# Eight gather buffers, one run of expert pairs and piece parts on DVE between two attentions of a language-model tower

### Which function is being tuned?

```python
h = h + _L0_attn_ref(_layernorm(h), ...)       # attention 0
h = h + _L0_ffn_ref(_layernorm(h), ...)        # 8 experts, top 2, and a shared expert
h = h + _L1_attn_ref(_layernorm(h), ...)       # attention 1
h = h + _L1_ffn_ref(_layernorm(h), ...)        # 32 experts, top 4

def moe_forward(x, ...):                        # inside _L0_ffn_ref
    ...
    routed_in = (xf[token_ids] * scores_sorted[:, None])
    h = square(relu(grouped_mm(routed_in, w_up)))        # bfloat16, hidden 352
    routed_out = grouped_mm(h, w_down)
    hs = square(relu(xf @ shared_w_up.T))                # float32
    shared_out = hs @ shared_w_down.T
    return combined.reshape(-1, 2, dim).sum(axis=1) + shared_out

def _L1_attn_ref(x, ...):
    q = x @ wq_lat @ wq_heads
    k = x @ wk_lat @ wk_heads
    v = x @ wv_lat @ wv_heads
    ...                                                  # causal softmax attention, 16 heads
```

### What was edited?

The list of steps is reordered: the second batch's normalization stands ahead of the shared expert's first two chunks, which come before the pairs; the 24 pairs of both batches are one run; the combines of batch 1 stand between the steps of the first latent chunk, and the second chunk's columns and latents ahead of the norm of batch 1. There are eight gather buffers in place of four, and all gathers stand ahead of the pieces on GpSimd. The shared expert's hidden rows have two buffers, the second in a part of `ks`, one row of which GpSimd sets to -1 again afterwards. The middle part of a piece is copied by DVE in place of ScalarE.

```diff
-def pair_steps(b, q):
+def pair_steps(qq):
...
+    out = [("pt", *divmod(qq + 2, NQ0))] if qq + 2 < B * NQ0 else []
+    if 0 <= qq + 1 < B * NQ0:
+        out += [("pu", *divmod(qq + 1, NQ0), part) for part in range(2)]
+    return out + ([("pd", *divmod(qq, NQ0))] if qq >= 0 else [])
...
-    for i in range(4):
-        out += [("pc", 4 * c + i), ("pm", 4 * c + i)]
-    return out + [("vv", c, 0), ("vv", c, 1)]
+    return [("ytr", c, k) for k in range(KD)] + [("lat", c, 0), ("lat", c, 1)] + \
+        [("pc", 4 * c + i) for i in range(4)] + [("vv", c, 0), ("vv", c, 1)]
...
+    norms, columns = [x for x in p1[at[3]:] if x[0] == "xnorm"], [x for x in p1[at[3]:] if x[0] != "xnorm"]
...
-    out += [("xrow", 0)] + p1[at[2]:at[3]] + shared_steps(0) + p1[at[3]:]
-    for q in range(-2, NQ0):
-        out += pair_steps(0, q)
-        if -1 <= q < 2:
-            out += r1[:4] if q < 0 else r1[4:6] if q < 1 else r1[6:] + [("xrow", 1)]
-    out += shared_steps(1)
-    for q in range(-2, NQ0):
-        out += pair_steps(1, q)
-        if q >= 3 and q - 3 < 8:
-            out.append(("comb", 0, q - 3))
-    out += norm_steps(0) + shared_steps(2) + shared_steps(3) + latent_steps(0)
-    tail = latent_steps(1)
+    out += [("xrow", 0)] + p1[at[2]:at[3]] + norms + shared[0][:up] + shared[1][:up] + shared[0][up:]
+    out += columns + shared[1][up:]
+    for qq in range(-2, B * NQ0):
+        out += pair_steps(qq)
+        if qq == -2:
+            out += r1[:5]
+        elif qq == -1:
+            out += r1[5:] + [("xrow", 1)]
+        elif 0 <= qq - NQ0 - 3 < 8:
+            out.append(("comb", 0, qq - NQ0 - 3))
+    out += norm_steps(0) + shared[2][:up] + shared[3][:up] + lat[0][:2] + shared[2][up:] + lat[0][2:4] + shared[3][up:]
     for t in range(8):
-        out += [("comb", 1, t)] + tail[2 * t:2 * t + 2]
-    return out + norm_steps(1) + latent_steps(2) + latent_steps(3)
+        out += lat[0][t + 4:t + 5] + [("comb", 1, t)]
+    out += lat[0][12:] + lat[1][:4] + norm_steps(1) + lat[1][4:]
+    return out + lat[2] + lat[3]
...
             def load_pair0(b, q):
                 qq = NQ0 * b + q
+                if q == 0:
+                    sp.wait_ge(sc0_out[b], 16 * NROW)
...
-                if t >= 4:
-                    pool.wait_ge(comb0, t - 3)
+                if t >= 8:
+                    pool.wait_ge(comb0, t - 7)
...
-            for t in range(12):
+            for t in range(NT):
                 gather0(t)
             pool.wait_ge(w_l1, 16 * 11)
-            for q in range(4):
+            for q in range(16):
                 third_part(NPC0 + q, QW)
-            gather0(12)
-            gather0(13)
...
+                if q == 3:
+                    pool.wait_ge(mx_mm[0], STEPS[0].where[("sdn", NQ - 1, 1)][0] + 1)
+                    pool.wait_ge(pc_3, NPC0 + 4)
+                    nc.gpsimd.memset(ks[QROWS:QROWS + 1, 2, :, :], -1.0).then_inc(ones_in, 1)
+                    pool.wait_ge(ones_in, 3)
+                elif q == 7:
+                    batch_bias(0)
+                elif q == 11:
                     batch_bias(1)
...
                     nc.vector.tensor_tensor(rem[:, a, :], qf[:, a, :], parts[:, a, 0, :], ALU.subtract).then_inc(pc_r, 1)
+                    dve.wait_ge(pc_r, q + 1)
+                    nc.vector.tensor_copy(parts[:, a, 1, :], rem[:, a, :]).then_inc(pc_12, 1)
...
-                def middle_part(q):
-                    a = (NPC0 + q) % NPS
-                    act.wait_ge(pc_r, q + 1)
-                    nc.scalar.activation(parts[:, a, 1, :], rem[:, a, :], ACT.Copy).then_inc(pc_12, 1)
```

More of the change, by code:

```diff
@@ L136, in shared_steps @@
     return [("sup", c, m) for m in range(len(HCH))] + [("sdn", c, half) for half in range(2)]
-def pair_steps(b, q):
[L141 to L144, removed]
+def pair_steps(qq):
[3 more added lines that the diff above has]
+    return out + ([("pd", *divmod(qq, NQ0))] if qq >= 0 else [])
 def latent_steps(c):
-    out = [("ytr", c, k) for k in range(KD)] + [("lat", c, 0), ("lat", c, 1)]
-    for i in range(4):
-        out += [("pc", 4 * c + i), ("pm", 4 * c + i)]
-    return out + [("vv", c, 0), ("vv", c, 1)]
+    return [("ytr", c, k) for k in range(KD)] + [("lat", c, 0), ("lat", c, 1)] + \
+        [("pc", 4 * c + i) for i in range(4)] + [("vv", c, 0), ("vv", c, 1)]
 def norm_steps(b):
@@ L164, in middle @@
     at = [p1.index(x) for x in (("xpr", 1, 0, 0), ("xstat", 1, 0, 0), ("xstat", 1, 1, 0), ("xnorm", 1, 0, 0))]
+    norms, columns = [x for x in p1[at[3]:] if x[0] == "xnorm"], [x for x in p1[at[3]:] if x[0] != "xnorm"]
     r0, r1 = route_steps(0), route_steps(1)
+    shared, lat = [shared_steps(c) for c in range(NQ)], [latent_steps(c) for c in range(NQ)]
+    up = len(HCH)
     out = [("left",)] + p1[:at[0]] + r0[:4] + p1[at[0]:at[1]] + r0[4:5] + p1[at[1]:at[2]] + r0[5:]
-    out += [("xrow", 0)] + p1[at[2]:at[3]] + shared_steps(0) + p1[at[3]:]
-    for q in range(-2, NQ0):
-        out += pair_steps(0, q)
-        if -1 <= q < 2:
-            out += r1[:4] if q < 0 else r1[4:6] if q < 1 else r1[6:] + [("xrow", 1)]
-    out += shared_steps(1)
-    for q in range(-2, NQ0):
-        out += pair_steps(1, q)
-        if q >= 3 and q - 3 < 8:
-            out.append(("comb", 0, q - 3))
-    out += norm_steps(0) + shared_steps(2) + shared_steps(3) + latent_steps(0)
-    tail = latent_steps(1)
+    out += [("xrow", 0)] + p1[at[2]:at[3]] + norms + shared[0][:up] + shared[1][:up] + shared[0][up:]
[9 more added lines that the diff above has]
+    out += norm_steps(0) + shared[2][:up] + shared[3][:up] + lat[0][:2] + shared[2][up:] + lat[0][2:4] + shared[3][up:]
     for t in range(8):
-        out += [("comb", 1, t)] + tail[2 * t:2 * t + 2]
-    return out + norm_steps(1) + latent_steps(2) + latent_steps(3)
+        out += lat[0][t + 4:t + 5] + [("comb", 1, t)]
+    out += lat[0][12:] + lat[1][:4] + norm_steps(1) + lat[1][4:]
+    return out + lat[2] + lat[3]
 def weave(seq, at, gap, steps):
@@ L277, in lm_tower @@
         shd_sb = arena[:, 6592:7360].rearrange("p (m d) -> p m d", m=3)
-        hs = arena[:, 7360:8896].rearrange("p (m t) -> p m t", m=3)
+        hs = [arena[:, 7360:8896].rearrange("p (m t) -> p m t", m=3),
+              ks[:, 2, :, :].rearrange("p h t -> p (h t)").bitcast(F32)[:, 0:1536].rearrange("p (m t) -> p m t", m=3)]
         xrow = arena[:, 8896:10944].bitcast(BF16).rearrange("p (j d) -> p j d", j=NROW)
@@ L286, in lm_tower @@
         xg0 = oN_flat[:, 0:1024].bitcast(BF16).rearrange("p (a i d) -> p a i d", a=NXG, i=2)
-        yg0 = oN_flat[:, 1024:2048].bitcast(BF16).rearrange("p (a k d) -> p a k d", a=4, k=TOP0)
-        y0 = oN_flat[:, 2048:2816].bitcast(BF16).rearrange("p (a i d) -> p a i d", a=NY, i=2)
+        yg0 = oN_flat[:, 1792:3840].bitcast(BF16).rearrange("p (a k d) -> p a k d", a=8, k=TOP0)
+        y0 = oN_flat[:, 1024:1792].bitcast(BF16).rearrange("p (a i d) -> p a i d", a=NY, i=2)
         xgT = tail[:, 0:1024].rearrange("p (a i k t) -> p a i k t", a=2, i=2, k=KD)
@@ L413, in lm_tower @@
         pc_mm, pc_f, pc_12, pc_3 = sem("piece_mm"), sem("piece_f"), sem("piece_12"), sem("piece_3")
-        pc_r, v_half = sem("piece_rest"), sem("values_half")
+        pc_r = sem("piece_rest")
         pc_out = [sem(f"piece_out{a}") for a in range(NPS)]
@@ L437, in lm_tower @@
         y0_in, w0_in, y0_out = sem("pair0_result"), sem("pair0_weights"), [sem(f"pair0_stored{a}") for a in range(NY)]
-        yg0_in, comb0 = [sem(f"token0_results{a}") for a in range(4)], sem("tokens0_combined")
+        yg_in, comb0 = [sem(f"token_results{a}") for a in range(8)], sem("tokens0_combined")
         sc_out = [sem(f"rows_scattered{g}") for g in range(len(GROUPS))]
@@ L443, in lm_tower @@
         y_out = [sem(f"pair_stored{a}") for a in range(NY)]
-        yg_in = [sem(f"token_results{a}") for a in range(NYG)]
         combined, late = sem("tokens_combined"), sem("route_consts")
@@ L599, in _ @@
             sp.wait_ge(mx_free[0][bank], n)
[L600 to L607, removed]
+            for qq in range(NXG):
+                load_pair0(0, qq)
+            for qq in range(B * NQ0):
+                if qq + NXG < B * NQ0:
+                    load_pair0(*divmod(qq + NXG, NQ0))
+                store_pair0(*divmod(qq, NQ0))
             def q1(i):
@@ L801, in gather0 @@
                         pool.wait_ge(y0_out[a], 16 * len(range(a, NQ0 * (b + 1), NY)))
-                if t >= 4:
-                    pool.wait_ge(comb0, t - 3)
+                if t >= 8:
+                    pool.wait_ge(comb0, t - 7)
                 for k in range(TOP0):
                     nc.gpsimd.indirect_dma_start(
-                        yg0[:, t % 4, k, :], None, ys0_d[b],
+                        yg0[:, t % 8, k, :], None, ys0_d[b],
                         bass.IndirectOffsetOnAxis(posu[:, t, k:k + 1].bitcast(U32), 0))\
-                      .then_inc(yg0_in[t % 4], 16)
+                      .then_inc(yg_in[t % 8], 16)
             def batch_bias(b):
```

(21 more changed lines are left out.)

### What did one profiled run look like?

One profiled execution on the slowest core, in us unless ns is written; L12 is line 12 of the kernel. 1 busy time (PEld: TensorE's weight loads), 2 busy tenths in 40 slices (PEclk: granted clock), 3 DMA queues, 4 the chain that ended last, 5 costly groups with the idle time before them and its releaser, 6 DMA issues. The chain is left out here.

```text
span 1082.2 us, 15926 instructions
## 1 busy us (share of the span) xinstructions
PE 858.5 (79%) x5260; PEld 504.2 (47%) x5260; DVE 639.5 (59%) x1629; ACT 514.4 (48%) x805; POOL 361.8 (33%) x436
## 2 busy tenths in 40 slices
PE   4768989999896776772769999999987569998810
PEld 2424433333474555441334444444353558997700
DVE  2486477777344647537278888888734543445623
ACT  1231246677623647332423666666664236665500
POOL 7572600000006362325321222222213766045155
PEclk9988879999978799986767999999988879999955
DMA  4113854331431233115714666666400979789653
GB/s 139 21 59 55 168 99 63 54 57 23 124 139 45 81 115 99 35 64 114 134 59 59 137 141 143 133 127 128 113 1 25 399 246 306 244 284 279 214 159 103
DMA packets 133104, 134.90 MB, mean 125 GB/s; under 512 B 13936, under 2 KB 116512, under 8 KB 131872
## 3 DMA queue, kind: packets, MB, share of 16 engines
q1 hardware_dynamic: 123920, 107.66, 39.7%
q0 software_dynamic: 9104, 26.23, 8.3%
HBM read 73.92 MB, written 65.82 MB: 129 GB/s over the span
## 5 line engine op out<-in xcount | busy, mean ns | idle before, releaser
L1313 ACT ACTIVATE arena<-ps 128x1024 f32<-128x1024 f32 (+5 forms) x288 | 240.7, 881 | 180.8 <-PE ps L1604 179.4
L1643 PE MATMUL ps<-ks,arena 96*128 96x307 bf16 (+4 forms) x640 | 187.3, 341 | 13.1 <-DVEq L1231 7.1
L1604 PE MATMUL ps<-arena,ks 97*128 97x512 bf16 (+5 forms) x576 | 153.4, 351 | 2.9 <-DMA arena<-mT 2.6
L912 DVE TENSOR_REDUCE mA<-ps 128x1 f32<-128x512 f32 (+3 forms) x216 | 135.0, 664 | 22.3 <-PE ps L1648 13.6
L1621 PE MATMUL ps<-arena 128*32 128x512 f32 (+5 forms) x1152 | 136.1, 544 | 1.8 <-ACT arena L1313 0.6
L1643 PEld LDWEIGHTS ps<-ks,arena 96*128 96x128 bf16 x640 | 57.7, 99 | 141.6 <-issue 48.5
L912 DVE TENSOR_REDUCE mbf<-ps 128x1 bf16<-128x307 f32 x256 | 103.4, 470 | 20.5 <-PE ps L1643 19.9
L1243 DVE COPY tail<-wbig 128x512 f32 x128 | 56.3, 440 | 82.1 <-issue 48.1
L853 POOL DMA_INDIRECT oN<-sorted_y,wk_sb x64 | 61.8, 966 | 96.7 <-DMA sorted_y<-tail 66.9
L735 POOL TENSOR_TENSOR post<-eps 128x1 f32<-128x1 f32 x64 | 12.3, 193 | 214.2 <-ACT arena L1313 214.2
L1559 PE MATMUL ps<-tail 128*128 128x128 f32 x512 | 69.7, 280 | 9.1 <-ACT tail L1495 5.5
(11 more groups left out here) (220 smaller groups left out, 1426.8 us busy)
## 6 DMA issues: line engine op xcount, KB each, us to landing
ks<-sorted_x SPq DMA_DIRECT2D x64, 256.0 KB, 3.8
sorted_y<-tail SPq DMA_DIRECT2D x64, 256.0 KB, 3.1
sorted_x<-wk_sb SPq DMA_DIRECT2D x10, 1280.0 KB, 8.9
arena<-q_parts SPq DMA_DIRECT2D x96, 128.0 KB, 5.1
wbig<-in_e_w SPq DMA_DIRECT2D x8, 1024.0 KB, 16.7
q_parts<-arena SPq DMA_DIRECT2D x16, 384.0 KB, 2.5
ks<-k_parts SPq DMA_DIRECT2D x48, 128.0 KB, 7.8
sorted_x<-wk_sb SPq DMA_DIRECT2D x2, 1792.0 KB, 11.7
```

The lines of the kernel that those rows point to most:

```text
L912: nc.vector.tensor_reduce(o, ps[:, bank, 0:per * w].rearrange("p (j k) -> p j k", j=per), AX.X, ALU.max).then_inc(free[bank], 1)
L1313: nc.scalar.activation(pT[0:n, g % 2, 2 * pair:2 * pair + 2, 0:w], ps[0:n, 2 * pair:2 * pair + 2, 0:w], ACT.Exp).then_inc(p_in[layer], 1)
L1604: mm = pe.matmul(ps[0:n, 2 * pair + j, 0:w], ks[0:QROWS + 1, a, hd, c * chunk:c * chunk + n], qs[0:QROWS + 1, a, hd, qh * QW + q0:qh * QW ...
L1643: mm = pe.matmul(ps[:, bank, j * w:(j + 1) * w], qs[0:QROWS, a, hd + j, qt * P:(qt + 1) * P], ks[0:QROWS, a, hd + j, k0:k0 + w], start=(j ...
```

### What were the times without the change?

| what | before |
|---|---|
| median of three runs | 1084.32 us |
| profiled execution: time, span | 1083.98 us, 1082.2 us |
| TensorE, weight loads, DVE busy | 858.5, 504.2, 639.5 us |
| ScalarE, GpSimd busy | 514.4, 361.8 us |
| granted TensorE clock, mean | 0.889 |
| chain that ended last | PE 33%, POOL 6%, DVE 3%, issue 3% |

### What did the forecast say?

The prediction took a chain of waits between the attentions, with no engine full, as the bound. Its terms, minus 8, minus 11 and minus 10, summed to minus 29 us: 1084 to 1055 us, range 1039 to 1071.

### What happened to the run time?

New time over old: 0.9716, so faster.

The changed kernel took 1056.26 us (median of four runs, 1048.53 to 1060.76); the kernel before, in the same set, 1087.89 us. The ratio is 0.9716, with a 95% interval of 0.9665 to 0.9768: 2.3 to 3.4% faster. Ratios are of fast runs; one of the four runs with the middle copy back on ScalarE, 1067.54 us, was slow and stands only in that kernel's median.

A forecast was written before the change was run, and what follows sets the result against it.

The forecast's parts named there:

- The pairs: Expert pairs between the attentions: in one run, pair 12 starts near 395, not 403 us, ending near 429: minus 8 us.
- From the last pair to the end of piece 7: Stretch after the pairs, up to GpSimd's third part of piece 7: 55 us in place of 66, minus 11.
- 28 us of TensorE: Part of the 55 us between last pair and piece 7: TensorE's work, counted at 28 us.
- 7 us of norm: Part of the same 55 us: the second norm, on ScalarE ahead of pieces 4 to 7, 7 us.
- the combines and copies: Part of the same 55 us: DVE's combines and copies, counted at 14 us.
- pieces 4 to 7: Part of the same 55 us: these pieces, behind the second norm, counted at 6 us.
- The predicted pace of 1.5 to 1.8 us a piece: Pieces handed between engines: with the middle copy on DVE, about 1.5 to 1.8 us each in place of 2.45.
- gathers that no longer wait: Between last pair and piece 7: gathers no longer wait for combines or pieces; no size of its own.
- From piece 7 to attention 1: Last stretch before attention 1: loads start earlier, stores queue behind them; 39 us in place of 49, minus 10.
- The 21 us: Part of the 39 us before attention 1: first loads keep the queue from 505.8 to 527.2 us, counted as 21.
- The slower outcome: Pair 12's load holds up stores and DVE becomes the bound: stage ends 12 us later, 1096 us; chance of slower 0.04.
- The load of pair 12: In that slower case, this waiting load holds up the stores behind it in the queue; no size of its own.

### Why was the prediction right in its sum, and where its steps missed?

The prediction said minus 29 us, to 1055 us; the stretch between the attentions became 28.7 us shorter, 241.5 to 212.9 us, and the kernel took 1056.3 us. The main cause is that the chain of waits ahead of attention 1 is shorter in two places: the expert pairs end about 9 us earlier as one run, and from the last pair to attention 1 it takes 95.0 us and not 114.9, as the last combine, and with it the norm of batch 1, comes 43.0 us after the last pair and not 70.8. Of the 19.9 us between 114.9 and 95.0 the new order behind the pairs carries 5.3 by itself; the rest is not taken apart by any run. Of what that frees, the order of SyncE's queue, in which the first loads of attention 1 stand ahead of four stores, keeps about 9 us from the end. That the sum came out to the microsecond is luck in part: its three terms missed by 0.9, 3.2 and 2.1 us, and the misses cancel.

The pairs (predicted minus 8): the last pair came 126.6 us after the stretch's start before and 117.8 after, minus 8.9. With the pairs of the two batches run apart again, and all else as changed, it came at 125.5 us and the kernel took 1070.1 us in place of 1056.3 (0.985 of the kernel before and not 0.972). Right in its mechanism; in five variants of the changed kernel that keep the one run the last pair came at 114.8 to 115.7 us, so the term is worth 8 to 12 us.

From the last pair to the end of piece 7 (predicted 66 to 55, minus 11): 65.8 to 58.0, minus 7.8. This is the term that was mis-sized most. Of its parts, 28 us of TensorE was right (DVE took the first piece 27.0 us after the last pair) and 7 us of norm too (478.1 to 485.1 us), but the combines and copies took 16.0 us, not 14, and pieces 4 to 7 8.1 us, not 6. Both are seen in DVE's instructions that run beside GpSimd's: four of the combines' adds took 1.26 us or more in place of 0.42. The predicted pace of 1.5 to 1.8 us a piece was missed: it is 1.90, for the same copy takes 0.43 us alone and 1.26 us when GpSimd works on the third part of the piece before. In DVE's timeline of the changed kernel, pieces 4 to 6, subtraction and copy:

```profile
485.13 0.68 DVE L1102 TENSOR_TENSOR arena<-arena 128x512 f32<-128x512 f32 x1
485.85 0.43 DVE L1104 CAST arena<-arena 128x512 bf16<-128x512 f32 x1
486.19 0.68 DVE L1102 TENSOR_TENSOR arena<-arena 128x512 f32<-128x512 f32 x1
486.91 1.26 DVE L1104 CAST arena<-arena 128x512 bf16<-128x512 f32 x1
488.09 0.68 DVE L1102 TENSOR_TENSOR arena<-arena 128x512 f32<-128x512 f32 x1
488.80 1.26 DVE L1104 CAST arena<-arena 128x512 bf16<-128x512 f32 x1
```

The same term also gave credit to parts that carry little by themselves: gathers that no longer wait, a shorter piece, and combines beside the first latents. With four gather buffers in place of eight, the way from the last pair to attention 1 was 98.2 us, and with the middle copy back on ScalarE 98.9, against 95.0; 1.3 and 3.1 us of that are transfers in SyncE's queue that were slower in those profiles, which leaves 1.9 and 0.7. With the steps behind the pairs put back in their old order TensorE waited 18.91 us for the normalized rows again, but the way was only 5.3 us longer, 100.3 us, and the kernel took 1062.9 us, 0.978 of the kernel before.

The reason is that the later of two chains decides. Before, the norm chain did, from the last combine of batch 1 over its norm to the last pieces: attention 1 began 44.1 us behind the last combine, and ScalarE waited for no store. After, the queue chain does, from piece 7 over the first loads and the stores behind them. An undone part that makes the norm chain longer is hidden until that chain is longer than the queue chain. So the parts' worths, taken one by one, do not add up to the 19.9 us gained behind the last pair. With the old order 14.6 us of these stayed: the last combine came at 62.1 us, 8.7 earlier than before, and attention 1 began 38.2 us behind it and not 44.1. Which of the gathers' place on GpSimd, the eight buffers and the copy on DVE brings the 8.7 us stays open, as none was undone together with the order.

From piece 7 to attention 1 (predicted 49 to 39, minus 10): 49.1 to 37.0, minus 12.1, and by the mechanism that was told: the first loads start earlier, the stores of pieces 8 to 11 queue behind them, and ScalarE waits 13.92 us with the next four. Its parts were 2.7 us to the first load (predicted 4), 23.7 for loads and stores (21 and 3) and 10.6 for the last pieces (11). The 21 us were misread, though: they were taken from the issue of the next store in the kernel before, at 527.24 us, but that store waited for piece 8, whose third part ended at 527.22 us, and not for the loads. In GpSimd's timeline of the kernel before:

```profile
526.06 1.16 POOL L708 TENSOR_TENSOR arena<-arena 128x512 bf16<-128x512 f32 x1 [18.15 <-ACT arena L1410]
```

That the loads themselves took about as long is luck. With half of the loads moved behind those stores, ScalarE's wait was 4.66 us, the way from the last pair to attention 1 9.1 us shorter, the stretch 201.0 us and the kernel 1042.3 us, 0.963 of the kernel before and not 0.972. So the queue was not only in the way, it set the end. From the last combine to attention 1 it took 42.9 us then, with the wait of 4.66 us for a store still in it, and 52.4, with no such wait, when the middle copy was back on ScalarE as well: only there is the copy's move seen to be worth about 9 us, in one profile each, while the timed runs of these two kernels can't be told apart.

The Trainium skill, "DMA: Bandwidth & Descriptors", section "Queues, rings and completion order", says that each DMA engine consumes the descriptors of one ring in order. ScalarE's wait of 13.92 us, and of 4.66 us with the order changed, fits that.

The slower outcome that the prediction named, DVE as the bound and 1096 us, did not come. DVE's busy time in the stretch grew only from 128.5 to 140.2 us of 212.9. The load of pair 12 did wait for the scatter, and SyncE issued it at 395.68 us, but TensorE then waited only 1.99 us for its rows, and 1.80 us at a later pair.

### What carries over to other kernels?

Where several parts are changed at once, write down the chains that meet at the next stage and take each one's length alone; a part's worth is what it takes from the chain that ends last, so undoing it alone can show next to nothing (0.7 us for the copy here), and the same undone part can cost more once the other chain is out of the way (9 us by the profiles here). After taking a wait away, look at what the freed engine waits for next, and at what stands ahead of it in an in-order queue: four stores behind twelve loads that weren't urgent cost about 9 us here. Before work is moved to DVE, look at what GpSimd does at that moment.

### What did the runs show of the hardware?

DVE and GpSimd held each other up instruction by instruction. In the changed kernel's GpSimd timeline the third parts of pieces 4 to 6 took 1.48 to 1.53 us beside DVE's subtractions and copies, that of piece 7 1.15 us beside a DVE copy out of `ps`. In its DVE timeline the first combine's two adds, of the same shape, took 0.42 and 1.27 us, the second beside GpSimd's third part, which took 1.21 us:

```profile
463.26 0.42 DVE L1094 TENSOR_TENSOR h<-oN,h 128x256 f32<-128x256 bf16 x1
463.71 1.27 DVE L1095 TENSOR_TENSOR h<-oN,h 128x256 f32<-128x256 bf16 x1
```

```profile
463.49 1.21 POOL L709 TENSOR_TENSOR arena<-arena 128x512 bf16<-128x512 f32 x1 [3.30 <-issue]
```

With four gather buffers GpSimd ran four third parts back to back, 4.48 us, and one add of DVE's took 5.23 us: it got no turn between them. The Trainium skill, "SBUF — State Buffer", section "Who interferes with whom", says that a DVE instruction with two SBUF inputs contends with a GpSimd instruction that reads SBUF, and that the port pair that the two engines share is an exclusive lock. These rows agree.

The same first loads and the stores behind them took 23.7 us in the changed kernel's profile and 26.8 us in those with the middle copy back on ScalarE and with the pairs in two runs, with the DMA engines busy throughout. While the loads were under way and the stores were not, the rate was 147 to 149 GB/s in the first and 129 to 131 in the other two. What makes the difference stays open.
